# Attention and quantised feed-forward on one core: x normalised by rows and bounced through DRAM, its statistics as sums taken by ScalarE

## The diff under test

x is normalised in its row form, in one pass of ScalarE with the row factors as they are. The normalised tile is stored to a scratch tensor in DRAM (`norm_rows`) and loaded back as blocks, which VectorE turns. Tiles 0 and 1 do not go that way: TensorE turns them. The small product, the masking, the copy and the masks' constants are gone. From tile 5 on mean and variance of x are no longer taken by VectorE: ScalarE adds up x, GpSimd makes the negative mean of the sum, ScalarE adds up the squares of x minus the mean, both passes writing their unused result to `ps_xt`. The turning of the probabilities is ahead of the feed-forward product in all steps but the last ones, x is loaded four steps ahead, and some small VectorE operations are in another order (the aggregation of the second statistics now precedes the scaling of the feed-forward output).

```diff
+BY_PE_ROWS = 2
+SUMS_FROM = PER_BATCH + 1
+def steady(base, d):
+    return not isinstance(base, int) or 0 < base + d < TAIL
...
+    norm_rows = nc.dram_tensor("norm_rows", [TILES * P, D], F32, kind="Internal").ap()
...
 @block.sync
+            def store_rows(base, n, row):
+                wait_count(sp, x_norm_ready, base, n + 1)
+                sp.dma_start(norm_rows[bass.ds(row, P), :], x_norm[:, slot(n, 2), :]).then_inc(norm_rows_stored, 16)
+
+            def load_rows(base, n, row):
+                quads = norm_rows[bass.ds(row, P), :].rearrange("(a i) d -> i a d", i=BLOCK)
+                wait_rows(sp, norm_rows_stored, base, n)
+                for b in range(QUADS):
+                    blocks = x_blocks[b * BLOCK:(b + 1) * BLOCK, slot(n, 4), :]
+                    sp.dma_start(blocks.rearrange("i (a c) -> i a c", a=QUADS),
+                                 quads[:, :, b * P:(b + 1) * P]).then_inc(x_blocks_loaded[slot(n, 2)], 16)
...
+                n = d + 1
+                if exists(base, n) and not is_tile(base, n, 1):
+                    load_rows(base, n, row + n * P)
+                n = d + 4
                 if exists(base, n):
                     wait_count(sp, x1_ready, base, n - 8 + 1)
                     load_x(row + n * P, slot(n, 8))
-                n = d + 3
-                if n % 2 == 0 and exists(base, n):
-                    wait_count(sp, x_norm_ready, base, n - 4 + 2)
-                    load_blocks(x_blocks, x_rows, row + n * P, n, 2, x_blocks_loaded)
...
+                n = d + 2
+                if exists(base, n):
+                    store_rows(base, n, row + n * P)
...
 @block.tensor
-                def spread_norm(n):
-                    wait_count(pe, norm1_masked_ready, base, n)
-                    wait_count(pe, norm1_spread_ready, base, n - 1)
-                    nc.tensor.matmul(ps_xt[:, 0:2 * QUADS], same_lane[:, :],
-                                     norm1_masked[:, slot(n, 2), :, :].rearrange("p a c -> p (a c)"),
-                                     start=True, stop=True).then_inc(spread_done, 1)
...
                 if is_tile(base, d, 0):
-                    for t in range(2, PER_BATCH):
-                        ctx_times_w(base, d + t, first_vw_banks[t])
+                    ctx_times_w(base, d + 2, first_vw_banks[2])
+                    turn_row_tile(1, first_xt_done)
+                    ctx_times_w(base, d + 3, first_vw_banks[3])
                     turn_probs(d)
-                    spread_norm(d + 2)
...
 @block.scalar
             def normalise(base, n):
-                k = slot(n, 2)
-                wait_count(act, spread_done, base, n)
-                wait_count(act, x_norm_ready, base, n - 1)
-                nc.scalar.activation(norm1_spread[:, k, :, :].rearrange("p a c -> p (a c)"), ps_xt[:, 0:2 * QUADS],
-                                     ACT.Copy).then_inc(norm1_spread_ready, 1)
-                wait_count(act, norm1_spread_ready, base, n)
-                wait_pair(act, x_blocks_loaded, base, n)
-                wait_count(act, xt_raw_ready, base, n - 2)
-                for a in range(QUADS):
-                    last = nc.scalar.activation(x_norm[:, k, a * P:(a + 1) * P],
-                                                x_blocks[:, slot(n, 4), a * P:(a + 1) * P], ACT.Identity,
-                                                bias=norm1_spread[:, k, a, 1:2],
-                                                scale=norm1_spread[:, k, a, 0:1])
-                last.then_inc(x_norm_ready, 1)
+                k = slot(n, 4)
+                wait_count(act, norm1_ready, base, n + 1)
+                if exists(base, n - 2) and not is_tile(base, n - 2, 0) and not is_tile(base, n - 2, 1):
+                    wait_rows(act, norm_rows_stored, base, n - 2)
+                nc.scalar.activation(x_norm[:, slot(n, 2), :], x_in[:, slot(n, 8), :], ACT.Identity,
+                                     bias=norm1[:, k, 1:2], scale=norm1[:, k, 0:1]).then_inc(x_norm_ready, 1)
+
+            def add_up_x(base, n):
+                wait_dma(act, x_loaded, base, n)
+                if is_tile(base, n, SUMS_FROM):
+                    act.wait_ge(xt_lo_ready, BY_PE_ROWS)
+                nc.scalar.activation(ps_xt[:, :], x_in[:, slot(n, 8), :], ACT.Identity,
+                                     accum_out=col(x_sum, n)).then_inc(x_sum_ready, 1)
+
+            def add_up_squares(base, n):
+                wait_count(act, neg_mean_ready, base, n + 1 - SUMS_FROM)
+                nc.scalar.activation(ps_xt[:, :], x_in[:, slot(n, 8), :], ACT.Square,
+                                     bias=scaled1[:, slot(n, 4), 0:1], scale=1.0,
+                                     accum_out=col(x_squares, n)).then_inc(x_squares_ready, 1)
...
+                if summed(base, d + 4):
+                    add_up_x(base, d + 4)
...
+                if summed(base, d + 4):
+                    add_up_squares(base, d + 4)
                 if exists(base, d - 1) and not is_tile(base, d - 1, LAST):
                     centre(d - 1)
+                if exists(base, d + 3):
+                    normalise(base, d + 3)
...
 @block.vector
-                turn_blocks(xt_raw[:, slot(n, 2), :, :], x_norm[:, slot(n, 2), :], xt_raw_ready)
+                turn_blocks(xt_raw[:, slot(n, 2), :, :], x_blocks[:, slot(n, 4), :], xt_raw_ready)
...
-                if exists(base, d + 3) and not in_loop(base):
+                if is_tile(base, d, 0):
                     x_statistics(base, d + 3)
...
-                if in_loop(base):
+                if is_tile(base, d, 1):
                     x_statistics(base, d + 3)
...
+                    if steady(base, d):
+                        nc.vector.reciprocal(col(inv_sum, d), col(prob_sum, d)).then_inc(inv_sum_ready, 1)
+                        nc.vector.bn_aggr(meanvar2[:, slot(n, 4), :],
+                                          stats2[:, slot(n, 4), :]).then_inc(meanvar2_ready, 1)
                 if exists(base, d - 2) and not last_batch(base):
                     scale_ffn(d - 2)
```

More of the change, by code:

```diff
@@ L65 @@
 TAIL_STEPS = PER_BATCH + 2
-FILLS = 8
+FILLS = 9
 WARM_UPS = 7
@@ L119, in wait_dma, with wait_pair, wait_blocks, wait_rows @@
     eng.wait_ge(sems[slot(n, ring)], base * (16 // ring) + (16 * uses - PHASE * (16 // ring)))
-def wait_pair(eng, sems, base, n, skipped=0):
-    uses = (PHASE + n) // 4 + 1 - skipped
+def wait_pair(eng, sems, base, n):
+    uses = (PHASE + n) // 4
     eng.wait_ge(sems[slot(n, 4) // 2], base * (4 * QUADS) + (16 * uses - 4 * PHASE) * QUADS)
+def wait_blocks(eng, sems, base, n):
+    eng.wait_ge(sems[slot(n, 2)], base * (8 * QUADS) + 8 * QUADS * (n - n % 2))
+def wait_rows(eng, sem, base, n):
+    stored = n + 1 - BY_PE_ROWS
+    if isinstance(base, int):
+        if base + stored > 0:
+            eng.wait_ge(sem, 16 * (base + stored))
+    else:
+        assert LOOP_FIRST + stored > 0
+        eng.wait_ge(sem, base * 16 + 16 * stored)
 def run_steps(eng, step, tail_steps=TAIL_STEPS):
@@ L181, in xattn_ffn_kernel @@
         scale1 = sb("scale1", [P, 2])
-        same_lane = sb("same_lane", [P, P])
-        own_block = sb("own_block", [P, QUADS, 2])
         eps1 = sb("eps1", [P, 1])
@@ L223, in xattn_ffn_kernel @@
         scaled1 = sb("scaled1", [P, 4, 2])
+        x_sum = sb("x_sum", [P, 4])
+        x_squares = sb("x_squares", [P, 4])
+        sum_scale = sb("sum_scale", [P, 1])
+        square_scale = sb("square_scale", [P, 1])
         var_eps1 = sb("var_eps1", [P, 4])
         norm1 = sb("norm1", [P, 4, 2])
-        norm1_masked = sb("norm1_masked", [P, 2, QUADS, 2])
-        norm1_spread = sb("norm1_spread", [P, 2, QUADS, 2])
         neg_max = sb("neg_max", [P, 4])
@@ L295, in xattn_ffn_kernel @@
         first_xt_done = sem("first_xt_done")
-        spread_done = sem("spread_done")
         first_ct_done = sem("first_ct_done")
@@ L308, in xattn_ffn_kernel @@
         scaled1_ready = sem("scaled1_ready")
+        x_sum_ready = sem("x_sum_ready")
+        neg_mean_ready = sem("neg_mean_ready")
+        x_squares_ready = sem("x_squares_ready")
         var_eps1_ready = sem("var_eps1_ready")
@@ L311, in xattn_ffn_kernel @@
         norm1_ready = sem("norm1_ready")
-        norm1_masked_ready = sem("norm1_masked_ready")
-        norm1_spread_ready = sem("norm1_spread_ready")
         x_norm_ready = sem("x_norm_ready")
+        norm_rows_stored = sem("norm_rows_stored")
         xt_raw_ready = sem("xt_raw_ready")
@@ L363, in col, with summed @@
             return tile[:, k:k + 1]
+        def summed(base, n):
+            return exists(base, n) and (not isinstance(base, int) or base + n >= SUMS_FROM)
         def batch_of(n):
@@ L422, in _ @@
             load_mask(1 * P, 1)
[L424 to L427, removed]
             def load_ffn_constants():
@@ L444, in step @@
                     load_blocks(ctx_in, ctx_flat, row + n * P, n, 2, ctx_loaded)
+                n = d + 1
```

(120 more changed lines are left out.)

14 lines of the change are left out of this document (removed).

## The computation

```python
def reference(x, ctx, mask, W, bias, weight_q, weight_scale, ffn_bias):
    # x, ctx: 8 x 512 x 512; mask: 8 x 512 x 512; W: 512 x 512; weight_q: 512 x 512 int8
    n = layernorm(x)                                     # over the last axis, eps 1e-5
    scores = einsum('bqd,bkd->bqk', n, ctx) / 0.72
    attn = softmax(scores) * mask
    o = einsum('bqk,bkd->bqd', attn, ctx) + bias
    x = x + einsum('bqd,de->bqe', o, W)
    m = layernorm(x)
    scale = maximum(max|m|, 1e-6) / 127.0                # one per row
    m_q = clip(round(m / scale), -128, 127).astype(int8)
    return x + (m_q @ weight_q.T) * scale * weight_scale + ffn_bias
```

## Where the time went without the edit

| | |
|---|---|
| median of 3 runs | 337.17 us |
| the profiled execution, its time / its span | 336.24 us / 334.4 us |
| TensorE matmul | 325.1 us (97%) |
| VectorE | 306.8 us (92%) |
| ScalarE | 227.3 us (68%) |
| GpSimd | 237.8 us (71%) |
| DMA, moved and mean rate | 47.67 MB, 143 GB/s |
| queue 1, share of 16 DMA engines | 54.3% |
| x_blocks loads | 60 of 128 KB, 3.5 us from issue to landing |
| out_tile stores | 31 of 256 KB, 2.2 us |
| granted TensorE clock | 1.00 |

### One profiled run, no edit

How to read it: one execution, slowest core, us unless ns; L and a number is a source line. 1 busy time by engine, 2 the same in 40 slices (tenths; PEclk the granted TensorE clock), 3 DMA queues, 4 the chain that set the end, 5 groups by cost and what they waited for, 6 DMA issues and landing times.

```text
span 334.4 us, 6070 instructions
## 1 busy us (share of the span) xinstructions
PE 325.1 (97%) x1582; PEld 260.9 (78%) x1582; DVE 306.8 (92%) x628; ACT 227.3 (68%) x456; POOL 237.8 (71%) x369
## 2 busy tenths in 40 slices
PE   8999999999999999999999999999999999999993
PEld 7887877777887888887788888877888787887772
DVE  3988899999899999999999999999999999999986
ACT  4468576777576778667677866767786676777751
POOL 5382677777778777787777778777777877767653
PEclk9999999999999999999999999999999999999999
DMA  7969755645546654555665456466554556400002
GB/s 224 290 177 229 166 128 142 156 124 147 140 127 173 172 144 121 139 153 140 173 172 135 132 132 162 130 173 169 134 134 130 158 139 173 141 33 31 31 33 95
DMA packets 64545, 47.67 MB, mean 143 GB/s; under 512 B 20112, under 2 KB 51088, under 8 KB 64528
## 3 DMA queue, kind: packets, MB, share of 16 engines
q1 hardware_dynamic: 64528, 47.47, 54.3%
HBM read 35.13 MB, written 8.39 MB: 130 GB/s over the span
## 4 chain that ended last, share of the span: by engine, by line
PE 68%; DVE 10%; ACT 3%; issue 2%; DMA 1%; SPq 0%; DVEq 0%; ACTq 0%
PE ps_attn L519 7%; PE ps_scores L519 6%; PE ps_scores L521 6%; PE ps_scores L520 6%; PE ps_attn L521 6%; PE ps_attn L520 6%; PE ps_ffn L693 6%; PE ps_vw L519 6%; PE ps_vw L521 6%; PE ps_vw L520 6%; PE ps_pt L511 3%; DVE neg_max L1075 1%; DVE abs_max L990 1%; DVE ffn_out L977 1%; DMA xq_t<-x_int 1%
## 5 line engine op out<-in xcount | busy, mean ns | idle before, releaser
L766 ACT ACTIVATE x_norm<-x_blocks,norm_spread 128x128 f32<-128x128 f32 x124 | 51.2, 483 | 2.3 <-ACT norm_spread L759 1.5
L1232 POOL TENSOR_TENSOR ct_lo<-ct_raw,ct_hi 128x512 fp32r<-128x512 f32 x28 | 36.3, 1298 | 21.4 <-ACT ct_hi L744 21.4
L519 PE MATMUL ps_attn<-vw_hi,pt_hi 128*128 128x512 f32 x124 | 51.4, 414 | 0.0
L850 ACT ACTIVATE x_neg<-x,meanvar 128x512 f32<-128x512 f32 x32 | 23.2, 724 | 40.2 <-DVE meanvar L1148 39.5
L519 PE MATMUL ps_vw<-w_hi,ct_hi 128*128 128x512 f32 x116 | 50.3, 434 | 0.0
L521 PE MATMUL ps_attn<-vw_hi,pt_lo 128*128 128x512 f32 x124 | 48.7, 393 | 0.0
L520 PE MATMUL ps_attn<-vw_lo,pt_hi 128*128 128x512 f32 x124 | 48.6, 392 | 0.0
L519 PE MATMUL ps_scores<-ct_hi,xt_hi 128*128 128x512 f32 x124 | 48.5, 392 | 0.0
L521 PE MATMUL ps_scores<-ct_hi,xt_lo 128*128 128x512 f32 x124 | 48.3, 390 | 0.0
L520 PE MATMUL ps_scores<-ct_lo,xt_hi 128*128 128x512 f32 x124 | 48.2, 389 | 0.0
L1185 POOL TENSOR_TENSOR scaled<-meanvar,scale 128x2 f32<-128x2 f32 x32 | 16.5, 516 | 43.7 <-DVE meanvar L939 43.7
(11 more groups left out here) (162 smaller groups left out, 774.1 us busy)
## 6 DMA issues: line engine op xcount, KB each, us to landing
x_in<-in_x_dram SPq DMA_DIRECT2D x32, 256.0 KB, 3.1
mask_in<-in_mask_BxSxS_fk_dram SPq DMA_DIRECT2D x32, 256.0 KB, 3.7
out_dram<-out_tile SPq DMA_DIRECT2D x31, 256.0 KB, 2.2
x_blocks<-in_x_dram SPq DMA_DIRECT2D x60, 128.0 KB, 3.5
ctx_in<-in_ctx_dram SPq DMA_DIRECT2D x56, 128.0 KB, 2.8
ctx_in<-in_ctx_dram SPq DMA_DIRECT2D x4, 256.0 KB, 4.4
x_blocks<-in_L_xattn_weights_dram SPq DMA_DIRECT2D x4, 256.0 KB, 5.6
xq_t<-x_int SPq DMA_TRANSPOSE x26, 2.4
```

Source lines behind the costliest of these rows:

```text
L519: nc.tensor.matmul(bank_, lhs_hi(t), rhs_hi(t), start=(t == 0), stop=False)
L766: last = nc.scalar.activation(x_norm[:, k, a * P:(a + 1) * P], x_blocks[:, slot(n, 4), a * P:(a + 1) * P], ACT.Identity, bias=norm1_spread ...
L1232: nc.gpsimd.tensor_tensor(ct_lo[:, batch_of(n), :, j * P:(j + 1) * P], ct_raw[:, slot(n, 2), :, :], ct_hi[:, batch_of(n), :, j * P:(j + 1) ...
```

## Forecast, written ahead of the run

The prediction took TensorE as the loop's limit, provided no other engine becomes it. From 337.2 us it took 7.0 (pair) and 1.0 (start and tail), added 0.5 (tile 1) and 0.6 (late probabilities): 330.3 us, range 327.8 to 333.6.

## On the chip

Change in run time: -2.6%.

The changed kernel takes 328.38 us (median of 4 runs, 327.46 to 329.85) against 338.06 us (336.64 to 339.20) for the kernel before on the same occasion: ratio 0.974, 95% interval 0.971 to 0.977. It is 2.6% faster. The profiled execution took 329.85 us, the slowest of the four, with a span of 328.0 us.

The account below looks back on a forecast made before the run.

Parts of the forecast that it names:

- The pair's cost: Small product pair spreading the norm's factors, in TensorE's stream: removal saves about 0.23 us a tile, 7.0 us over 31 tiles.
- The step that failed: In the loop TensorE is the limit, busy 97.37 of 97.40 us; the change is worth what leaves its stream.
- The price on ScalarE: One scaling and two accumulating passes replace four scalings and a copy: near 0.6 us more a tile, 82% of the step.
- The bounce through DRAM: Store of 2.2 us and block load of 3.5 us fit the lookahead with one or two microseconds to spare.
- late probabilities: Probabilities, ready just as TensorE reaches their transposes, may come late: 0.6 us added to the forecast.
- the first steps and the tail: Where VectorE's chain leaves TensorE small gaps, the change may return 1 us more.
- turning tile 1 on TensorE: Turning tile 1 on TensorE gives back about 0.5 us of the gain.

## Afterwards

### Why the time came out where the prediction had it, and what it had wrong

**The main cause.** The kernel before had two limits of nearly the same length, and the change shortened both. In the steady part TensorE's list of work for one tile took 9.74 us. VectorE's took 9.67 us. That number comes from the kernel before with the small product that spreads the row factors (one instruction, a pair in the trace) taken out of TensorE's list and the other work left as it was: the period fell only from 9.74 to 9.67 us and the time from 337.0 to 335.75 us. In the changed kernel the same pair is worth 6.0 us: with a pair's worth of work put back into TensorE's list it took 334.63 us instead of 328.60 us. That is 6.0 of the 8.4 us that the change brought side by side on one chip; most of the rest lies in the first steps, and its cause is open. VectorE's list was shortened in two ways. The statistics of x went to ScalarE: put back on VectorE, the time rose to 331.58 us. The aggregation of the second statistics was moved ahead of the scaling of the feed-forward output, so that ScalarE starts its centring sooner and VectorE no longer stands 0.22 us a tile waiting for it: with the old order (and the reciprocal of the sums in its old place too) on top of the statistics put back, the wait and the period of 9.67 us returned and the time was 335.02 us. So without the pair the new order is worth 3.4 us, and the move of the statistics 3.0 us more. What the move of the statistics alone would give, with the old order, was not run. The pass over x took VectorE 0.69 us, so a list of 9.67 us would come to about 9.0 us; that is an estimate from these two numbers, and by it the move alone would have put VectorE below TensorE's 9.49 us.

**The pair's cost.** The prediction read 0.23 us a tile and 7.0 us in all from the spacing of the products. The size was nearly right, on the condition that VectorE is relieved as well: the changed kernel's period is 9.76 us with the pair's work and 9.49 us without, 0.27 us, and the pair is worth 6.0 us by the medians, 5.4 us of it between tiles 3 and 28. The kernel as it was before has the same pair for 1.3 us.

**The step that failed.** The prediction held that TensorE alone is the limit and that the change is worth what it takes from TensorE's stream, while VectorE, busy 92.73 of 97.40 us in the loop, would merely gain slack. Taken by itself that step forecasts some 330 us for the removal of the pair alone; measured is 335.75 us. TensorE was the slower of the two, but only by 0.07 us of its 9.74 us a tile. The prediction made it a condition that no other engine becomes the limit. The changed kernel met it, but only because the change also relieves VectorE, a relief that the prediction gave no part in the gain; so far the sum came out by luck. The evidence lay in the trace of before. From one tile's statistics to the next, VectorE's operations follow each other without a gap save one wait of 0.22 us for ScalarE, and between 100 and 290 us no wait of VectorE for TensorE stands in the list of waits. In the changed kernel, where VectorE has slack, it waits for TensorE at every tile, 7.4 us in that stretch (the trace of the 328.33 us execution). The 5% that seemed idle in the kernel before was that one wait for ScalarE, itself released by VectorE's own aggregation, and gaps of 0.03 to 0.04 us between operations that depend on each other; a faster TensorE gives back neither.

The Trainium skill, Perfetto Trace Analysis, "Identifying the Most-Contended Engine", has the engine with the highest occupancy optimised first, but warns that TensorE's matmul busy share is no good measure of how close it is to its roofline. The traces agree as far as they go: with the pair taken out of the kernel before, TensorE was still busy 188.94 of 190.00 us, against 189.94 us with it, while VectorE's list, busy 182.02 us both times, set the pace.

**The price on ScalarE.** The prediction put 0.6 us more a tile and called that 82% of the shorter step; by its own numbers (6.99 + 0.6 us of 9.49) it is 80%. Measured are 8.0 us more in all (227.3 to 235.3), 0.25 us a tile, and 77% of the stretch from 100 to 290 us (146.05 of 190.00 us). The two accumulating passes cost 583 and 687 ns with 186 and 191 ns for reading each sum, but consecutive operations overlap, and the four scalings and the copy that fell away had taken 1.8 us a tile. ScalarE did not become the limit: between 100 and 290 us it still waits 12.2 us for the product of ctx and W and 9.5 us for the maximum of the scores.

**The bounce through DRAM.** Expected to fit into the lookahead, and it did. No row of the waits between 100 and 290 us names x's blocks, with a store of 256 KB landing after 2.7 us and a block load of 64 KB after 2.0 us, where the prediction had 2.2 and 3.5 us. The prediction counted four more issues every two tiles; with the two stores it is six (120 loads of blocks and 30 stores, where there were 60 loads). The time that the prediction set aside for late probabilities, 0.6 us, was not needed; TensorE does not wait for them in that stretch. For the transposing DMA of the quantised tile TensorE waited 2.7 us in total in the trace of before, and in two traces of the changed kernel 4.5 us (the slowest execution, 329.85 us) and 1.5 us (the one of 328.33 us). So the waits differ more between executions than between the kernels, and whether the bounce's traffic lengthens them is not shown.

**The start, and how the sum came out.** The prediction expected 1 us back from the first steps and the tail, 0.5 us lost by turning tile 1 on TensorE and 0.6 us lost by late probabilities: together 0.1 us lost. The pair was to bring 7.0 us. Side by side on one chip the change brought 8.4 us (337.00 to 328.60 us), 6.0 of them the pair's, so the rest brought 2.4 us. In the traces it lies at the ends: 2.3 us by tile 3 and 0.4 us behind tile 28. The forecast of 330.3 us thus came as near as it did because a pair priced 1.0 us too high made up for part of that. With the pair's work and VectorE's statistics both put back the kernel was still 1.8 us faster than before (335.22 against 337.02 us), and in its trace ScalarE's exponential of tile 3 is 1.6 us earlier (49.84 against 51.45 us). Which part of the rewritten start does that, the turning of tile 1 on TensorE, the earlier weight conversion or the new orders, stays open. Loading x four tiles ahead is not one of them, as both kernels do that.

### What to carry to other kernels

Before pricing what a change takes from the busiest engine, lay out the next engine's list over one period. If it shows no wait for the busiest one, it is a second limit here, whatever its busy share says, and relief of either alone brought little: 1.3 us for the pair, and 0.6 us for the statistics with the pair's work in place (335.22 to 334.63 us). Both together, with the new order, gave the gain. A wait of 0.2 us for a result that a neighbour could have started sooner belongs to that list, and an aggregation of 0.16 us moved ahead of a scaling of 0.75 us removed it. Test two suspected limits as a square of four kernels, each with and without, since one-at-a-time runs from either end give different prices for the same part.

### What the runs showed of the hardware beyond that

The small fp32 product of 8 columns costs TensorE's list as much as one of 512 columns. By the starts of its neighbours it takes 0.23 us, the spacing of the large products, and by the period of the changed kernel with and without it 0.27 us. Its two records together are 0.28 us long. One scaling of a 128x512 tile took 803 ns on ScalarE, where four of 128x128 with their own factors took 1.65 us from first start to last end.

The Trainium skill, Perfetto Trace Analysis, "Optimizing Scalar/DVE Operations", says of ScalarE and VectorE that the profiled latency of an instruction is longer than the time the engine is busy, as its write acknowledgement overlaps the next instruction. The traces agree that the records overlap: the scaling of the feed-forward output is recorded with 0.75 us, and the aggregation behind it starts 0.67 us after it (202.37 and 203.04 us in the kernel before). A list is therefore measured from start to start, and not by adding durations.
